# A vision-transformer block on one core: three more FFN units with 384-column down-products, and one gate spread moved ahead of a down-product

## The chip, the cores and the metric

The kernel runs as one program on one core of one Trainium2 chip. The metric is the device time of one execution in microseconds. Five engines matter, each with its own instruction queue that is worked off in order: PE (matrix products; its weight loads are listed as PEld), DVE (vector), ACT (activations), POOL (a second, slower elementwise engine) and SP (output transfers). They wait for each other with semaphores.

## The reference, cut to what matters

An image batch becomes 576 tokens of width 192. A token mixer (a long convolution done by a Fourier transform, gates, an output projection) is added to them. Then comes the part that is changed, a mixture of 8 experts over the layer-normalised tokens, in which every expert is computed and a token's two best are weighted:

```python
logits = jnp.einsum('bne,ef->bnf', x, router_w) + router_b
probs = jax.nn.softmax(logits, axis=-1)
topk_probs, topk_idx = jax.lax.top_k(probs, TOP_K)
...
gates = gates.at[jnp.arange(T)[:, None], flat_idx].add(flat_w)
out = jnp.zeros((T, E), dtype=x.dtype)
for e in range(NUM_EXPERTS):
    h = jax.nn.gelu(flat_x @ w1[e] + b1[e], approximate=False)
    y = h @ w2[e] + b2[e]
    out = out + y * gates[:, e:e + 1]
```

The result is the residual stream `h` plus this `out`. The hidden width is 8 x 288 = 2304.

## The kernel before, in words

**Precision.** Products are made of rounded high parts and the low parts that are left over. For the FFN's second matrix a product is high x high, high x low and low x high, summed in PSUM. So each activation needs a rounding copy (`high`, on ACT) and a subtraction that gives the low part (`low`, on DVE or POOL).

**Tokens.** The 576 tokens are five tiles: 0 to 3 with 128 tokens, 4 with 64. The FFN goes over them in two chunks (`CHUNKS`): chunk 0 is tiles 0 and 1 (256 columns), chunk 1 is tiles 2, 3 and 4 (320 columns). The 2304 hidden units are HC = 18 blocks of 128, so there are 36 steps, numbered i: 0 to 17 are chunk 0, 18 to 35 chunk 1. Two steps make a unit u = i // 2: units 0 to 8 are chunk 0, 9 to 17 chunk 1.

**A step.** PE computes `up(i)` (five matmuls into bank 6 or 7), ACT `gelu(i)` into a ring of five, ACT two steps later `high(i)`, then DVE or POOL `low(i)`. `POOLED` lists the steps whose `low` is POOL's: 18 to 33 before. `gelu(i)` waits for `low(i - 5)`.

**A unit.** PE's `down(u)` multiplies both steps of a unit with the second matrix, tile by tile. Its product comes in one of three shapes. Narrow: three matmuls of 192 columns per tile and step (L1263 to L1265). Wide: one matmul of 384 columns that gives high x high and high x low in two halves of a bank (L1260), and one of 192 (L1261); two matmuls in place of three, on the same columns. Stacked, for the 64-token tile 4: L1269, L1270, L1272. Before, wide is used for tiles 2 and 3 in units 9 to 13 (`UNITS <= u < NARROW`). DVE's `take(u)` then adds the product, times the gate of the unit's expert, to the residual stream in SBUF (L930): 192 columns per tile where it was narrow, both halves (384) where it was wide. The second halves gather in `h2_both[:, 1]`, and one addition (L960, the fold) puts them to the first once the last wide unit is taken. `down(u)` waits for `take(u - 2)`.

**The units whose experts are mixed.** In units 6 (chunk 0) and 15 (chunk 1), `REST` in the code, each hidden column has its own expert. There the gate is applied before `down`: PE's `spread` copies the gates over the partitions (L1223), DVE's `weigh` multiplies the activation with them (L905), and ACT's `high` then takes that product. The four steps are 12, 13, 30 and 31; the fourth spread and weigh belong to step 31. Spreads 2 and 3 write the upper part of banks 5 and 4, in which the stacked tile of the units has its products too.

**Router.** Chunk 0's router runs before the FFN. Chunk 1's runs inside it: PE's `logits(1)` (L1182 to L1185) after `down(5)`, DVE's `logits(1)` (L851 to L868), POOL's `exponentials(1)` (L439), DVE's `gate_values(1)` (L875 to L890), PE's `gates_across(1)` (L1198), which also waits for `take(9)`, DVE's `gates_down(1)` (L898).

**What sets the order.** No planner: each engine's queue is the order in which its block is written. The main loops of PE and DVE run over a count i, and offsets place the parts: PE does `up(i)` and, at even i from 6, `down((i - 6) / 2)`, so `down(5)` is at i = 16 and `down(13)` at i = 32; DVE does `take((i - 5) / 2)` at odd i from 5. A queue stands still at an instruction whose semaphore is not up, and all that is behind it stands too.

The five-matmul helper that every `up` goes through has the line L1054, the store of a finished tile L377 or L698.

Of the kernel before, what the change touches and what calls it, by code (L numbers as in the profile page):

```python
# [36 lines left out]
D = 192  # L37
# [16 lines left out]
HC = E * HID // 128  # L54
# [1 line left out]

UNITS = HC // 2
REST = 6
NARROW = 2 * UNITS - 4
POOLED = tuple(range(HC, 2 * HC - 2))  # L60
EXPERT = [u - (u > REST) for u in range(UNITS)]

GATE_COL = [(192, 128), (320, 128), (448, 128), (576, 128), (704, 64)]
# [49 lines left out]
def build(nc, xt, tokw, win, binx, rows128, rows65, rows108, late128, b2, w1, w2, c_sel, out):  # L113
# [3 lines left out]
    with ctx:  # L117
# [158 lines left out]
        def unit_bank(u, t):  # L276

            if stacks(t):
                return bank[4 + u % 2], 0
            if u >= UNITS:  # L280
                return bank[2 * (u % 2) + t - CHUNKS[-1][0]], 0
            return bank[u % 2], (t - CHUNKS[u // UNITS][0]) * D

        def low_made(i):

            if i in POOLED:
                return gml_pool, i - HC + 1
            return gml_done, i + 1 if i < HC else i + 1 - len(POOLED)

        def wide(u, t):  # L290

            return UNITS <= u < NARROW and not stacks(t)

        def spread_bank(r, w):

# [24 lines left out]
        def stacks(t):  # L320

            return 2 * TT[t][1] <= 128
# [58 lines left out]
        def _(pool):  # L381
# [105 lines left out]
            inverse_deviation(1, 3)  # L487
            inverse_deviation(1, 4)
            low_w1(5)
            exponentials(1)  # L490

            def low(i):

                c = steps[i][0]
                ts = CHUNKS[c]
                pool.wait_ge(gmh_done, i + 1)
                r = rest_of(i)
                whole = ge[:, i % GE_RING] if r is None else gm[:, r % 2]
                for run in (ts[:-1], ts[-1:]):
                    src = slice(high_cols(c, run[0]).start, high_cols(c, run[-1]).stop)  # L500
                    dst = slice(low_cols(c, run[0]).start, low_cols(c, run[-1]).stop)
                    last = g.tensor_tensor(gmhl[:, i % RING, dst], whole[:, src],  # L502
                                           gmhl[:, i % RING, src].bitcast(f32), ALU.subtract)
                last.then_inc(gml_pool, 1)

            for i in POOLED:
                low(i)

        @block.scalar
# [191 lines left out]
        def _(dve):  # L701
# [230 lines left out]
            def take(u):  # L932

                c = u // UNITS
                order = tile_order(c)
                dve.wait_ge(ghl_ready, 3 * c + 1)
                if u == UNITS:
                    dve.wait_ge(second_blank, 1)
                if u % UNITS:
                    dve.wait_ge(taken, taken_by(u - 1))  # L940
                if u == NARROW:
                    dve.wait_ge(folded, 1)
                for k, t in enumerate(order):
                    alone = unit_bank(u, order[-1])[0] is not unit_bank(u, t)[0]
                    if alone:
                        dve.wait_ge(unit_done, sum(len(CHUNKS[v // UNITS]) - 1 for v in range(u)) + k + 1)
                    else:
                        dve.wait_ge(down_done, u + 1)
                    op = take_tile(u, t, 0)
                    if stacked(u, t):  # L950
                        op.then_inc(half_taken, 1)
                    else:
                        op.then_inc(taken, 1)
                if stacked(u, order[0]):
                    dve.wait_ge(half_taken, u - UNITS + 1)
                    take_tile(u, order[0], 1).then_inc(taken, 1)
                if u == NARROW - 1:
                    full = slice(CHUNKS[-1][0], CHUNKS[-1][-1])
                    dve.wait_ge(taken, taken_by(u))
                    v.tensor_tensor(h2_s[:, full, :], h2_s[:, full, :], h2_both[:, 1, full, :], ALU.add).then_inc(folded, 1)  # L960

# [50 lines left out]
            logits(0)  # L1012

            for i in range(NS + TAKE_LAG):
                if i < NS and rest_of(i) in (0, 1, 2):
                    weigh(i)
                if i - 1 < NS and rest_of(i - 1) == 3:
                    weigh(i - 1)
                if i in LOW_STEPS:
                    low_w2(LOW_STEPS[i])  # L1020
                if i - TR2_LAG in LN2_STEPS:
                    cut(1, LN2_STEPS[i - TR2_LAG])
                if 1 <= i <= NS and i - 1 not in POOLED:
                    low(i - 1)
                if i == MERGE_STEP - 1:
                    residual(2)
                    residual(3)
                    residual(4)
                    gate_values(0)
                if i in LN2_STEPS:  # L1030
                    stats(1, (LN2_STEPS[i],), h2_s)
                if i + 1 in GATE_STEPS:
                    gates_down(GATE_STEPS[i + 1])
                if i == ROUTE_STEP - 1:
                    logits(1)
                if i == ROUTE_STEP + 4:
                    gate_values(1)
                if i >= TAKE_LAG and (i - TAKE_LAG) % 2 == 1:
                    take((i - TAKE_LAG) // 2)

        @block.tensor
        def _(pe):
# [183 lines left out]
            def down(u):  # L1226
# [6 lines left out]
                if u < 2:  # L1233
                    pe.wait_ge(y_done[u], 2)
                else:
                    pe.wait_ge(taken, taken_by(u - 2))
                if u == UNITS:
                    pe.wait_ge(dl_ready, 2)
                    pe.wait_ge(gm_done, 2)
                if u in (2 * UNITS - 5, 2 * UNITS - 4):  # L1240
                    pe.wait_ge(gm_done, u - 2 * UNITS + 8)
                if u == 2 * UNITS - 7:
# [4 lines left out]
                for t in tile_order(c):  # L1247
                    s, n = TT[t]
                    b, at = unit_bank(u, t)
                    acc, both = b[:n, at:at + D], b[:, at:at + D]  # L1250
                    opens = True
                    if k == REST:
                        width, rows = (2 * n, both) if stacked(u, t) else (n, acc)
                        mm(rows, gT[:, s:s + width], b2_hl[:, :], start=True, stop=False)
                        opens = False
                    for i in (2 * u, 2 * u + 1):
                        r, j, ends = i % RING, steps[i][1], i % 2 == 1
                        high, low = (gmhl[:, r, cols(c, t)] for cols in (high_cols, low_cols))
                        if wide(u, t):
                            mm(b[:n, :2 * D], high, w2_hl[:, j, :, :], start=opens, stop=False)  # L1260
                            last = mm(acc, low, w2_hl[:, j, 0, :], start=False, stop=ends)  # L1261
                        elif not stacked(u, t):
                            mm(acc, high, w2_hl[:, j, 0, :], start=opens, stop=False)  # L1263
                            mm(acc, high, w2_hl[:, j, 1, :], start=False, stop=False)  # L1264
                            last = mm(acc, low, w2_hl[:, j, 0, :], start=False, stop=ends)  # L1265
                        else:
                            stack = gmhl[:, r, high_cols(c, t).start:low_cols(c, t).stop]
                            if not ends:
                                mm(both, stack, w2_hl[:, j, 0, :], start=opens, stop=False)  # L1269
                            mm(acc, high, w2_hl[:, j, 1, :], start=False, stop=False)  # L1270
                            if ends:
                                last = mm(both, stack, w2_hl[:, j, 0, :], start=False, stop=True)  # L1272
                        opens = False
                    if t != tile_order(c)[-1]:
                        last.then_inc(unit_done, 1)
# [42 lines left out]
            for i in range(NS + DOWN_LAG):  # L1318
                if i < NS:
                    up(i)  # L1320
                if i == MERGE_STEP:
                    merge(2)
                    merge(3)
                    merge(4)
                if i in GATE_STEPS:
                    gates_across(GATE_STEPS[i])
                if i < NS and rest_of(i) in (0, 1):
                    spread(i)
                if i > DOWN_LAG and (i - DOWN_LAG) % 2:
                    down((i - DOWN_LAG) // 2)  # L1330
                if i < NS and rest_of(i) == 2:
                    spread(i)
                if i - 1 < NS and rest_of(i - 1) == 3:
                    spread(i - 1)
                if i - TR2_LAG in LN2_STEPS:
                    t = LN2_STEPS[i - TR2_LAG]
                    transpose(1, t, TR2_BANK[t], tr2_done)
                if i == ROUTE_STEP:
                    logits(1)
# [107 lines left out]
```

## Time and profile before

| | us |
|---|---|
| three runs | 103.39, 103.91, 104.5 (median 103.91) |
| profiled execution, its own time | 103.59 |
| its span, first to last instruction | 101.8 |
| outside the span | 1.8 |
| busy: PE, PEld, DVE, ACT, POOL | 96.0, 88.8, 75.3, 61.8, 59.1 |
| chain that ended last: PE, DVE, DMA | 67%, 18%, 5% of the span |

The trace is read as follows. A row of the timeline gives the start and the duration of an instruction in microseconds. A PE duration holds the whole way through the array, and the next matmul begins before it ends: what a matmul costs in a full queue is the distance between two starts, not its duration. Idle time stands in brackets behind a row, with what ended it. Rows that were merged (x2, x4) give the time from the first start to the last end. The granted clock was 1.00, full speed, from 54 us to the end.

### The profile page before, as it was taken

Reading aid. Unit: us, or ns where it says so; the run is one execution under the profiler, and the core shown is the slowest. Engines: PE = TensorE matmul, PEld = TensorE weight load, DVE = VectorE, ACT = ScalarE, POOL = GpSimd, SP = SyncE. Lnnn points to the kernel's source line nnn. Section 1 sums busy time; section 2 is a strip of 40 time slices with the busy share of each in tenths; the row PEclk is TensorE's granted clock in tenths of the full one; section 3 lists DMA queues with packets and bytes.
Section 4 is the critical chain, followed back from the end, with each engine's and each line's share of the span. In section 5 each row is a group of like instructions: output and inputs, shape, how many; then the busy total and the mean of one; then the engine's idle time right before and its main releaser. Section 6 shows DMA issues by size and latency. Waiting matters only on the chain.

```text
span 101.8 us, 2176 instructions
## 1 busy us (share of the span) xinstructions
PE 96.0 (94%) x726; PEld 88.8 (87%) x726; DVE 75.3 (74%) x223; ACT 61.8 (61%) x144; POOL 59.1 (58%) x88
## 2 busy tenths in 40 slices
PE   5999999999999999999999999999999999979980
PEld 2379987999998898879999999999998998969980
DVE  3008899989899918999997994996276668768790
ACT  0531499789988879947699853655544664266000
POOL 7934035377879589999469000595677465729000
DMA  2999999991000000000000000000110000000003
GB/s 22 363 410 408 319 374 394 395 387 57 0 0 3 6 0 0 0 3 6 0 0 0 0 6 0 3 0 0 37 40 6 0 0 3 0 0 0 0 6 97
DMA packets 4275, 8.52 MB, mean 84 GB/s; under 512 B 506, under 2 KB 1960, under 8 KB 4264
## 3 DMA queue, kind: packets, MB, share of 16 engines
q1 hardware_dynamic: 3654, 7.48, 20.7%
q10 hardware_dynamic: 578, 0.89, 2.4%
q8 instruction: 6, 0.10, 0.4%
q14 instruction: 5, 0.04, 0.2%
q0 software_dynamic: 32, 0.02, 0.1%
HBM read 7.94 MB, written 0.44 MB: 82 GB/s over the span
## 4 chain that ended last, share of the span: by engine, by line
PE 67%; DVE 18%; DMA 5%; issue 4%; ACT 2%; ACTq 0%; DVEq 0%
PE bank L1054 28%; PE bank L1265 6%; PE bank L1264 6%; PE bank L1263 6%; DMA tokw_s<-tokw 5%; PE bank L1153 4%; DVE h_both L930 3%; PE bank L1260 3%; DVE x_s L786 2%; DVE st L711 2%; PE bank L1261 1%; PE bank L1269 1%; PE bank L1270 1%; PE bank L1078 1%; DVE xtl L748 1%
## 5 line engine op out<-in xcount | busy, mean ns | idle before, releaser
L660 ACT ACTIVATE x_s<-bank,pk 128x256 f32<-128x256 f32 (+1 forms) x36 | 17.9, 497 | 18.6 <-PE bank L1054 18.4
L930 DVE SCALAR_TENSOR_TENSOR h_both<-bank,gt,h_both 128x192 f32<-128x192 f32 (+2 forms) x47 | 20.3, 455 | 7.9 <-PE bank L1272 4.7
L1054 PE MATMUL bank<-xth,w_h 128*128 128x256 f32 (+1 forms) x72 | 21.8, 309 | 0.1
L502 POOL TENSOR_TENSOR gmhl<-x_s,gmhl 128x256 fp32r<-128x256 f32 (+1 forms) x32 | 16.2, 540 | 9.1 <-ACT gmhl L674 9.0
L1054 PE MATMUL bank<-xtl,w_h 128*128 128x256 f32 (+1 forms) x72 | 20.2, 295 | 0.0
L674 ACT ACTIVATE gmhl<-x_s 128x256 fp32r<-128x256 f32 (+1 forms) x36 | 15.6, 437 | 1.4 <-DVE x_s L905 0.8
L1265 PE MATMUL bank<-w_hl,gmhl 128*128 128x192 f32 (+1 forms) x54 | 14.7, 273 | 0.0
L1264 PE MATMUL bank<-w_hl,gmhl 128*128 128x192 f32 (+1 forms) x54 | 14.7, 273 | 0.0
L1263 PE MATMUL bank<-w_hl,gmhl 128*128 128x192 f32 (+1 forms) x54 | 14.7, 271 | 0.0
L1054 PEld LDWEIGHTS bank<-xth,w_h 128*128 128x128 f32 x72 | 13.6, 188 | 0.9 <-ACT x_s L660 0.5
L1054 PEld LDWEIGHTS bank<-xtl,w_h 128*128 128x128 f32 x72 | 13.5, 188 | 0.0
L439 POOL TENSOR_TENSOR ex<-euler,dl 128x16 f32<-128x16 f32 (+1 forms) x2 | 7.1, 3549 | 8.7 <-DVE dl L856 8.7
L1078 PE MATMUL bank<-tokw_s,x_s 128*128 128x192 f32 (+1 forms) x60 | 10.8, 333 | 0.2 <-DMA tokw_s<-tokw 0.2
L1078 PEld LDWEIGHTS bank<-tokw_s,x_s 128*128 128x128 f32 (+1 forms) x60 | 9.4, 182 | 1.9 <-DMA x_s<-xt 1.4
L1054 PE MATMUL bank<-xth,w_l 128*128 128x256 f32 (+1 forms) x36 | 10.6, 294 | 0.0
L1265 PEld LDWEIGHTS bank<-w_hl,gmhl 128*128 128x128 f32 (+1 forms) x54 | 10.2, 190 | 0.0
L1264 PEld LDWEIGHTS bank<-w_hl,gmhl 128*128 128x128 f32 (+1 forms) x54 | 10.2, 189 | 0.0
L1263 PEld LDWEIGHTS bank<-w_hl,gmhl 128*128 128x128 f32 (+1 forms) x54 | 10.2, 189 | 0.0
L916 DVE TENSOR_TENSOR gmhl<-x_s,gmhl 128x256 fp32r<-128x256 f32 (+1 forms) x22 | 9.0, 425 | 1.1 <-ACT gmhl L674 1.0
L427 POOL TENSOR_TENSOR rs<-mv,minus_half 128x1 f32<-128x1 f32 (+1 forms) x7 | 4.8, 682 | 4.1 <-DVE mv L718 4.0
L1054 PEld LDWEIGHTS bank<-xth,w_l 128*128 128x128 f32 x36 | 6.8, 190 | 0.0
L1153 PE MATMUL bank<-pk,x_s 108*128 108x72 f32 (+1 forms) x64 | 6.3, 250 | 0.1
(157 smaller groups left out, 240.6 us busy)
## 6 DMA issues: line engine op xcount, KB each, us to landing
stage<-w SPq DMA_DIRECT2D x6, 384.0 KB, 9.8
stage<-w SPq DMA_DIRECT2D x6, 288.0 KB, 12.1
x_s<-xt SPq DMA_DIRECT2D x3, 384.0 KB, 6.3
win_s<-win SPq DMA_DIRECT2D x1, 768.0 KB, 8.1
x_s<-xt SPq DMA_DIRECT2D x3, 192.0 KB, 4.6
tokw_s<-tokw ACTq DMA_DIRECT2D x1, 384.0 KB, 4.9
tokw_s<-tokw ACTq DMA_DIRECT2D x1, 288.0 KB, 3.9
out<-h_both SPq DMA_DIRECT2D x3, 96.0 KB, 1.7
```

The costliest lines, as they stand in the source:

```text
L439: g.tensor_tensor(ex[:, w, :], powers_of, dl[:, w, :], ALU.pow).then_inc(exp_done, 1)
L502: last = g.tensor_tensor(gmhl[:, i % RING, dst], whole[:, src], gmhl[:, i % RING, src].bitcast(f32), ALU.subtract)
L660: nc.scalar.activation(ge[:, i % GE_RING, :w], bank[6 + i % 2][:, :w], ACT.Gelu, bias=par_s[:, P_B1 + j:P_B1 + j + 1]).then_inc(gelu_done, 1)
L674: nc.scalar.activation(gmhl[:, i % RING, :w], src, ACT.Copy).then_inc(gmh_done, 1)
L916: last = v.tensor_tensor(gmhl[:, i % RING, dst], whole[:, src], gmhl[:, i % RING, src].bitcast(f32), ALU.subtract)
L930: return v.scalar_tensor_tensor(acc, src, gt[:n, t, e:e + 1], acc, ALU.mult, ALU.add)
L1054: last = mm(dst, a, b, start=start and k == 0, stop=stop and k == len(terms) - 1)
L1078: last = mm(bank[t % 2][:n, :D], x_s[:, KP * s + k * n:KP * s + (k + 1) * n], tokw_s[:, k, :], start=k == 0, stop=k == KP - 1)
L1153: last = mm(bank[k][:d1 - d0, g * PTOK:(g + 1) * PTOK], p_s[part][:, h * PAIRS // 2 + g, d0:d1], inv_s[:, part, :], start=part == 0, stop= ...
L1263: mm(acc, high, w2_hl[:, j, 0, :], start=opens, stop=False)
L1264: mm(acc, high, w2_hl[:, j, 1, :], start=False, stop=False)
L1265: last = mm(acc, low, w2_hl[:, j, 0, :], start=False, stop=ends)
```

## The change

1. Units 5, 6 and 7 become wide in both tiles of chunk 0 (`WIDE`). Their products, and those of unit 8, lie one tile to a bank (`unit_bank`), so units 5 and 7 write banks 2 and 3, in which spreads 0 and 1 stood: `down(5)` now waits for the second weigh, a wait that unit 9 had. In unit 6 the matmul with the bias comes behind the first wide one.
2. The takes of units 5 to 7 are of 384 columns, and a second fold (L962 after) follows unit 7's.
3. `low` of steps 10 to 13 goes from DVE to POOL, in front of `exponentials(1)`.
4. DVE's `take(5)` is written ahead of `logits(1)`.
5. The fourth spread is one place further up in PE's queue, ahead of `down(13)`, and the fourth weigh ahead of `take(13)` on DVE.

```diff
-NARROW = 2 * UNITS - 4
-POOLED = tuple(range(HC, 2 * HC - 2))
+WIDE = tuple(range(UNITS - 4, UNITS - 1)) + tuple(range(UNITS, 2 * UNITS - 4))
+FOLDED = (UNITS - 2, 2 * UNITS - 5)
+POOLED = tuple(range(HC - 8, HC - 4)) + tuple(range(HC, 2 * HC - 2))
...
-            if u >= UNITS:
-                return bank[2 * (u % 2) + t - CHUNKS[-1][0]], 0
-            return bank[u % 2], (t - CHUNKS[u // UNITS][0]) * D
+            k = t - CHUNKS[u // UNITS][0]
+            if u >= WIDE[0]:
+                return bank[2 * (u % 2) + k], 0
+            return bank[u % 2], k * D
...
-            return UNITS <= u < NARROW and not stacks(t)
+            return u in WIDE and not stacks(t)
...
-            exponentials(1)
...
             for i in POOLED:
+                if i == HC:
+                    exponentials(1)
                 low(i)
...
-                if u == NARROW:
-                    dve.wait_ge(folded, 1)
+                if u - 1 in FOLDED:
+                    dve.wait_ge(folded, c + 1)
...
-                if u == NARROW - 1:
-                    full = slice(CHUNKS[-1][0], CHUNKS[-1][-1])
+                if u in FOLDED:
+                    full = slice(CHUNKS[c][0], CHUNKS[c][1] + 1)
...
-                if i < NS and rest_of(i) in (0, 1, 2):
+                if i < NS and rest_of(i) is not None:
                     weigh(i)
-                if i - 1 < NS and rest_of(i - 1) == 3:
-                    weigh(i - 1)
...
-                if i == ROUTE_STEP - 1:
-                    logits(1)
                 if i == ROUTE_STEP + 4:
                     gate_values(1)
                 if i >= TAKE_LAG and (i - TAKE_LAG) % 2 == 1:
                     take((i - TAKE_LAG) // 2)
+                if i == ROUTE_STEP - 1:
+                    logits(1)
...
+                if u == WIDE[0]:
+                    pe.wait_ge(gm_done, 2)
                 if u == UNITS:
                     pe.wait_ge(dl_ready, 2)
-                    pe.wait_ge(gm_done, 2)
...
-                    if k == REST:
+                    if k == REST and not wide(u, t):
...
                             mm(b[:n, :2 * D], high, w2_hl[:, j, :, :], start=opens, stop=False)
+                            if k == REST and opens:
+                                mm(acc, gT[:, s:s + n], b2_hl[:, :], start=False, stop=False)
...
+                if i - 1 < NS and rest_of(i - 1) == 3:
+                    spread(i - 1)
                 if i > DOWN_LAG and (i - DOWN_LAG) % 2:
                     down((i - DOWN_LAG) // 2)
                 if i < NS and rest_of(i) == 2:
                     spread(i)
-                if i - 1 < NS and rest_of(i - 1) == 3:
-                    spread(i - 1)
```

PE's queue around the fourth spread (L1223, into bank 4). Before, it follows the last matmul of `down(13)` (L1261, bank 3) and precedes `up(33)`:

```order
L1261 MATMUL bank3<-w2_hl,gmhl 128x192
L1223 MATMUL bank4<-gT,sel_r 128x320
L1054 MATMUL bank7<-xth,w1_h 128x320
L1054 MATMUL bank7<-xth,w1_l 128x320
L1054 MATMUL bank7<-xtl,w1_h 128x320
```

After the change, it stands between the last matmul of `up(32)` and the stacked tile of `down(13)`:

```order
L1054 MATMUL bank6<-xth,w1_h 128x320
L1054 MATMUL bank6<-xtl,w1_h 128x320
L1223 MATMUL bank4<-gT,sel_r 128x320
L1272 MATMUL bank5<-w2_hl,gmhl 128x192
L1273 MATMUL bank5<-w2_hl,gmhl 64x192 x2
L1275 MATMUL bank5<-w2_hl,gmhl 128x192
L1261 MATMUL bank2<-w2_hl,gmhl 128x384
```

So the spread has moved up past the whole of `down(13)`.

DVE's queue at the same place. Before: the end of `take(12)` (bank 4), the third weigh (L905, from bank 5), the four parts of `take(13)`, the fold, the fourth weigh (from bank 4), the start of `take(14)`:

```order
L930 SCALAR_TENSOR_TENSOR h2_both<-bank4,gt,h2_both 64x192
L905 TENSOR_TENSOR x_s<-bank5,x_s 128x320
L930 SCALAR_TENSOR_TENSOR h2_both<-bank5,gt,h2_both 64x192
L930 SCALAR_TENSOR_TENSOR h2_both<-bank2,gt,h2_both 128x2x192
L930 SCALAR_TENSOR_TENSOR h2_both<-bank3,gt,h2_both 128x2x192
L930 SCALAR_TENSOR_TENSOR h2_both<-bank5,gt,h2_both 64x192
L960 TENSOR_TENSOR h2_both<-h2_both 128x384
L905 TENSOR_TENSOR x_s<-bank4,x_s 128x320
L930 SCALAR_TENSOR_TENSOR h2_both<-bank4,gt,h2_both 64x192
```

After the change:

```order
L932 SCALAR_TENSOR_TENSOR h2_both<-bank4,gt,h2_both 64x192
L907 TENSOR_TENSOR x_s<-bank5,x_s 128x320
L907 TENSOR_TENSOR x_s<-bank4,x_s 128x320
L932 SCALAR_TENSOR_TENSOR h2_both<-bank5,gt,h2_both 64x192
L932 SCALAR_TENSOR_TENSOR h2_both<-bank2,gt,h2_both 128x2x192
L932 SCALAR_TENSOR_TENSOR h2_both<-bank3,gt,h2_both 128x2x192
L932 SCALAR_TENSOR_TENSOR h2_both<-bank5,gt,h2_both 64x192
L962 TENSOR_TENSOR h2_both<-h2_both 128x384
L932 SCALAR_TENSOR_TENSOR h2_both<-bank4,gt,h2_both 64x192
```

The fourth weigh has moved up past `take(13)` and the fold.

DVE's queue around chunk 1's router. Before, the last rows of `logits(1)` and then `take(5)` (two of 192 columns, bank 1), a low part of w2 (L753) and `low(15)`, `low(16)`:

```order
L859 MAX_INDEX ix<-mx,lg 128x8 x3
L862 CAST ixf<-ix 128x6
L865 TENSOR_TENSOR m1<-pk128,ixf 128x24
L866 TENSOR_TENSOR m2<-pk128,ixf 128x24
L868 TENSOR_TENSOR mk<-m1,m2 128x24
L930 SCALAR_TENSOR_TENSOR h2_both<-bank1,gt,h2_both 128x192 x2
L753 TENSOR_TENSOR w2_hl<-stage2,w2_hl 128x3x192
L916 TENSOR_TENSOR gmhl<-x_s,gmhl 128x256 x2
```

After the change, the first rows of `logits(1)` (L853) with what stands ahead of them, `low(14)` and `take(5)` from banks 2 and 3:

```order
L755 TENSOR_TENSOR w2_hl<-stage2,w2_hl 128x3x192
L918 TENSOR_TENSOR gmhl<-x_s,gmhl 128x256
L932 SCALAR_TENSOR_TENSOR h2_both<-bank2,gt,h2_both 128x2x192
L932 SCALAR_TENSOR_TENSOR h2_both<-bank3,gt,h2_both 128x2x192
L853 TENSOR_TENSOR lg<-bank5,pk128 128x16
L853 TENSOR_TENSOR lg<-bank5,pk128 64x8
L853 TENSOR_TENSOR lg<-bank5,lg 128x16
L853 TENSOR_TENSOR lg<-bank5,lg 64x8
```

`take(5)` has moved up past the whole of `logits(1)`, and is twice as wide.

## Rows read from the trace of the kernel before

**Rows 1.** Busy time by stretch, all engines; (x) is the instruction count.
```profile
54.00:86.10 32.10, 32.10 (x253) 31.47 (x252) 23.31 (x73) 18.41 (x49) 17.29 (x26) 1.00 0.02 8
62.00:73.50 11.50, 11.50 (x96) 11.50 (x95) 7.64 (x37) 5.54 (x14) 7.23 (x7) 1.00 0.00 2
86.10:90.60 4.50, 3.63 (x26) 3.25 (x24) 3.24 (x7) 1.85 (x6) 2.01 (x4) 1.00 0.00 0
90.60:98.90 8.30, 8.30 (x74) 8.15 (x74) 6.51 (x18) 2.91 (x7) 3.16 (x6) 1.00 0.01 2
```

**Rows 2.** Timeline of PE, 85.9 to 90.6 us: start, duration, line, [idle before].
```profile
85.98 0.31 PE L1054 MATMUL bank<-xtl,w_h 128*128 128x320 f32 x1
86.42 0.33 PE L1269 MATMUL bank<-w_hl,gmhl 128*128 128x192 f32 x1
88.02 0.33 PE L1223 MATMUL bank<-gT,sel_r 128*128 128x320 f32 x1
89.51 0.31 PE L1054 MATMUL bank<-xtl,w_h 128*128 128x320 f32 x1
90.55 0.33 PE L1269 MATMUL bank<-w_hl,gmhl 128*128 128x192 f32 x1 [0.73 <-DVE x_s L905]
```

**Rows 3.** Timeline of DVE, 83.6 to 90 us.
```profile
83.64 2.12 DVE L930 SCALAR_TENSOR_TENSOR h_both<-bank,gt,h_both 64x192 f32<-64x192 f32 x4 [0.90 <-PE bank L1272]
85.78 0.49 DVE L905 TENSOR_TENSOR x_s<-bank,x_s 128x320 f32<-128x320 f32 x1
87.17 2.12 DVE L930 SCALAR_TENSOR_TENSOR h_both<-bank,gt,h_both 64x192 f32<-64x192 f32 x4 [0.90 <-PE bank L1272]
89.32 0.56 DVE L960 TENSOR_TENSOR h_both<-h_both 128x384 f32<-128x384 f32 x1
89.91 0.49 DVE L905 TENSOR_TENSOR x_s<-bank,x_s 128x320 f32<-128x320 f32 x1
```

**Rows 4.** Timeline of PE, unit 5 (narrow, to L1182) and unit 9 (wide, to L1054).
```profile
60.91 0.25 PE L1263 MATMUL bank<-w_hl,gmhl 128*128 128x192 f32 x1
62.23 0.20 PE L1182 MATMUL bank<-rw_hl,xth 128*128 128x16 f32 x1
...
73.72 0.36 PE L1260 MATMUL bank<-w_hl,gmhl 128*128 128x384 f32 x1
74.87 0.33 PE L1054 MATMUL bank<-xth,w_h 128*128 128x320 f32 x1
```

**Rows 5.** Groups by line and shape: count, busy us, mean ns, idle before.
```profile
L930 DVE SCALAR_TENSOR_TENSOR h_both<-bank,gt,h_both 128x192 f32<-128x192 f32 x22 | 8.3, 408 | 2.4 <-PE bank L1265 2.2
L930 DVE SCALAR_TENSOR_TENSOR h_both<-bank,gt,h_both 128x384 f32<-128x384 f32 x10 | 6.0, 617 | 0.3
L502 POOL TENSOR_TENSOR gmhl<-x_s,gmhl 128x256 fp32r<-128x256 f32 x16 | 11.9, 742 | 9.1 <-ACT gmhl L674 9.0
```

**Rows 6.** Timeline of POOL, 62 to 72 us.
```profile
64.67 4.18 POOL L439 TENSOR_TENSOR ex<-euler,dl 128x24 f32<-128x24 f32 x1 [8.54 <-DVE dl L856]
```

**Rows 7.** Timeline of DVE, 62 to 66 us.
```profile
62.01 0.42 DVE L916 TENSOR_TENSOR gmhl<-x_s,gmhl 128x256 fp32r<-128x256 f32 x1 [0.25 <-ACT gmhl L674]
63.52 0.24 DVE L851 TENSOR_TENSOR lg<-bank,pk 128x16 f32<-128x16 f32 x2 [1.09 <-PE bank L1185]
```

**Rows 8.** Timeline of ACT, 85 to 87 us: the GELU of step 31.
```profile
85.59 0.53 ACT L660 ACTIVATE x_s<-bank,pk 128x320 f32<-128x320 f32 x1 [1.50 <-PE bank L1054]
```

**Rows 9.** Timelines of DVE (`take(9)`) and PE (`gates_across(1)`).
```profile
74.02 2.11 DVE L930 SCALAR_TENSOR_TENSOR h_both<-bank,gt,h_both 64x192 f32<-64x192 f32 x4 [1.12 <-PE bank L1272]
...
76.35 0.55 PE L1198 MATMUL bank<-pk,ghl 128*48 128x128 f32 x3
```

**Rows 10.** The same gate product (L882) for chunk 0 and chunk 1, on DVE.
```profile
46.98 1.21 DVE L882 TENSOR_TENSOR gt<-em,re 128x16 f32<-128x16 f32 x1
...
70.49 0.18 DVE L882 TENSOR_TENSOR gt<-em,re 128x24 f32<-128x24 f32 x1
```

**Rows 11.** POOL beside the first of them.
```profile
45.19 2.97 POOL L410 TENSOR_TENSOR w_hl<-stage,w_hl 128x576 fp32r<-128x576 f32 x2
```

More of the change, by code:

```diff
@@ L279, in unit_bank @@
                 return bank[4 + u % 2], 0
-            if u >= UNITS:
-                return bank[2 * (u % 2) + t - CHUNKS[-1][0]], 0
-            return bank[u % 2], (t - CHUNKS[u // UNITS][0]) * D
+            k = t - CHUNKS[u // UNITS][0]
+            if u >= WIDE[0]:
+                return bank[2 * (u % 2) + k], 0
+            return bank[u % 2], k * D
         def low_made(i):
-            if i in POOLED:
-                return gml_pool, i - HC + 1
-            return gml_done, i + 1 if i < HC else i + 1 - len(POOLED)
+            made = POOLED if i in POOLED else tuple(k for k in range(NS) if k not in POOLED)
+            return gml_pool if i in POOLED else gml_done, made.index(i) + 1
         def wide(u, t):
-            return UNITS <= u < NARROW and not stacks(t)
+            return u in WIDE and not stacks(t)
         def spread_bank(r, w):
@@ L498, in low @@
                 whole = ge[:, i % GE_RING] if r is None else gm[:, r % 2]
-                for run in (ts[:-1], ts[-1:]):
+                for run in ((ts[:-1], ts[-1:]) if stacks(ts[-1]) else (ts,)):
                     src = slice(high_cols(c, run[0]).start, high_cols(c, run[-1]).stop)
@@ L936, in take @@
                 dve.wait_ge(ghl_ready, 3 * c + 1)
-                if u == UNITS:
+                if u == WIDE[0]:
                     dve.wait_ge(second_blank, 1)
@@ L1236, in down @@
                     pe.wait_ge(taken, taken_by(u - 2))
+                if u == WIDE[0]:
+                    pe.wait_ge(gm_done, 2)
                 if u == UNITS:
                     pe.wait_ge(dl_ready, 2)
-                    pe.wait_ge(gm_done, 2)
                 if u in (2 * UNITS - 5, 2 * UNITS - 4):
```

## The prediction, made before the changed kernel ran

> **What bounds the kernel now.** I read the busy time by stretch first. From 54.00 to 86.10 us PE is busy 32.10 of 32.10 us, DVE 23.31, ACT 18.41, POOL 17.29 [rows 1]: in that stretch only PE's own work can be shortened. From 86.10 to 90.60 PE is busy only 3.63 of 4.50, and from 90.60 to 98.90 again 8.30 of 8.30 [rows 1]. So the part of the kernel that the change touches is a full PE queue with one hole in it. After the last matmuls only the last take and the output transfer follow, which the change doesn't touch.
>
> Next I read the timeline of PE around the hole. From 88.02 to 89.51 stand eleven 320-column matmuls, the spread and two `up`, 0.149 us from start to start. `up(32)` issues its last at 85.98, so PE is free at 86.13. `down(13)` starts at 86.42: it had to wait 0.29. `up(34)` issues its last at 89.51, so PE is free at 89.66; `down(14)` starts at 90.55, a wait of 0.89, of which the row counts the 0.73 after the modelled end, and it names L905, a weigh, as the releaser [rows 2].
>
> Why that weigh is late stands in DVE's timeline. `take(12)` runs 83.64 to 85.76, the third weigh to 86.27 (it ends the first wait), then DVE idles 0.90 us for `down(13)`, then come `take(13)` to 89.29, the fold to 89.88, and only then the fourth weigh, 89.91 to 90.40 [rows 3]. `down(14)` needs it because its stacked product goes into bank 4, where the fourth spread's result lies until it is weighed. So 2.12 us of take and 0.56 us of fold stand in front of a 0.49 us instruction on which PE waits.
>
> **Term 1: three units become wide.** Unit 5 takes from 60.91 to 62.23 on PE, twelve matmuls of 192 columns, 1.32 us. The same two tiles of unit 9, wide, take from 73.72 to 74.87, 1.15 us [rows 4]. The matmuls are of the same shapes (128 rows, 128 weights, 384 and 192 columns), so this price is seen, not supposed. Saved per unit: 1.32 - 1.15 = 0.17. Units 6 and 7 have the same twelve; unit 6's two bias matmuls remain and only change places. Three units: **0.51 us**, all on PE, in the stretch in which PE never idles. The bounds are 0 and what dropping four matmuls of twelve would give if the 384 columns cost no more than 192: 4 x 0.11 = 0.44 a unit, 1.3 in all. I take the 0.51, from the row of the same shape.
>
> What must hide for it to count. PE now needs everything up to 0.51 us sooner.
> - DVE loses four low parts, and gains six takes of 0.617 in place of 0.408 us [rows 5], 6 x 0.21 = 1.25, and a fold of 0.56, as the other fold [rows 3]. The bias unit's take has no 384-column row of its own kind; I put it at 0.617 too, at worst. In the stretch 62.00 to 73.50 DVE is busy 7.64 of 11.50 [rows 1], so some 9.5 us would be used of the 11.0 that are left of it (11.50 less the 0.51). It is cover, with 1.5 us to spare.
> - `take(5)` now stands ahead of the router. The router's first instruction waited 1.09 us for PE's logits and began at 63.52; `low(14)` ended at 62.43 [rows 7]. Two takes of 0.617 fit from 62.4 to 63.6, while PE's logits come 0.17 sooner, so the router starts within 0.1 us of where it did.
> - POOL gains four low parts of 0.742 [rows 5], 3.0 us, in the 8.54 us that it idled before the exponentials [rows 6]. The units that need them are two steps behind, so nothing waits.
> - `down(5)` waits for the second weigh. That weigh has fewer low parts ahead of it on DVE than before, and PE passes its spread a whole unit earlier; I count nothing.
>
> **Term 2: the fourth spread and weigh sooner.** Counted from the trace's own times, the spread is now issued at 86.13 instead of 88.02. It waits for `take(12)`, done at 85.76. Its 0.15 us on PE fall into the 0.29 in which PE waited for the third weigh anyway, so `down(13)` still starts at 86.42, and the 0.15 behind it are gone. The GELU of step 31 ends at 86.12 [rows 8]. The spread, 0.33 long, ends at about 86.46; a hand-over takes 0.15 us (third weigh's end, 86.27, to `down(13)`, 86.42), so the fourth weigh runs from 86.6 to 87.1. DVE idled until 87.17 [rows 3], so `take(13)` is not moved. PE then runs `down(13)`, 1.60 us from 86.42, and ten matmuls of two `up`, 1.49, and is free at 89.51. The weigh was what came last for `down(14)`, so its other needs were met before. From 90.55 to 89.51: **1.04 us** (0.89 of wait and the 0.15). The bounds: 0 if another wait takes its place, and 1.04, since the first wait of 0.29 has another cause, `take(12)`.
>
> What is late next there? `take(14)` waits for the fold, which ends at 89.88 as before, while the first product of unit 14 comes some 0.75 us after 89.51 (87.17 less 86.42 at `down(13)`), at 90.26: 0.38 us of room. High and low part of step 31 come earlier with the weigh. The rest of the tail is PE without a hole [rows 1] and what PE starts.
>
> **Sum.** 0.51 + 1.04 = 1.55 us. The profiled execution took 103.59 us (span 101.8): 102.04. The median of the three runs is 103.91, 0.32 above it, which gives 102.36. I forecast **102.2**, between them. A difference of 1%, some 1.04 us, is about what a measurement of this kernel can tell from no change.
>
> **Where a rule speaks against it.** The gate product of chunk 0, 16 elements a partition, took 1.21 us on DVE, that of chunk 1, 24 elements, 0.18 [rows 10]; beside the first, POOL was working on two long subtractions in SBUF, 45.19 to 48.16 [rows 11]. So DVE and POOL can hold each other up, by up to 1.03 us for one instruction here. The change adds POOL work, and moves the fold and the gate values next to POOL's low parts of steps 18 to 20. The Trainium skill says so too ("SBUF — State Buffer", section "Who interferes with whom"): a DVE instruction with two SBUF inputs contends with a GpSimd instruction that reads SBUF, and whichever comes second is blocked until the first is done. By that rule the forecast would lose what rival 3 below works out from rows; the trace agrees in this one pair of rows, and what decides is whether the overlaps fall on a path.
>
> **Rivals.**
> 1. *The wide units give nothing in chunk 0.* For it: something other than PE may set the pace once PE is 0.5 us quicker, for example ACT. Against: ACT is busy 18.41 of 32.10 [rows 1]. Only term 2 is left: 103.59 - 1.04 = 102.55. Chance 0.13.
> 2. *The wait at `down(14)` comes back under another name*, say because the fourth weigh, behind its spread, runs into `take(13)` and pushes fold and `take(14)`. The room is 0.07 us at the weigh and 0.38 at the fold. Only term 1 is left: 103.1. Chance 0.12.
> 3. *DVE falls behind between the router and `gates_across(1)`.* PE's `gates_across(1)` waits for `take(9)`, which ended at 76.13, 0.22 before PE began it at 76.35 [rows 9]; it is the first place where a late DVE stops PE, one for one. The first 1.5 us of extra delay are the idle time worked out above. Fold, two gate products and one subtraction each held up for one low part on POOL (0.742) make 3.0: PE would stop for 1.5 less the 0.2, the gain would shrink to about 0.3, 103.3. Chance 0.08. If more of the router's and low parts' instructions are held up, at 1.03 each, the point from which the kernel is **slower** is a backlog of 1.5 + 0.2 + 1.55 = 3.25 us, four such instructions; with five, 5.2 us, it is 1.9 slower: 105.5. Against it: POOL was busy 7.23 of the 11.50 us there before, too, and DVE's 37 instructions took 7.64 together [rows 1], 0.21 each. Chance 0.06.
>
> That the change doesn't do what it says is excluded for term 2 by the written order; for term 1 it is rival 1.
>
> **How the numbers follow.** The forecast has 0.61. The predicted time is its own. The range is 101.4 to 103.5: below, the forecast from the fast side of the runs (103.39 - 1.55 = 101.8) with 0.4 for what the removed wait may bring beyond; above, rival 2 and the milder half of rival 3 at the level of the median (103.91 - 0.51 = 103.4). What is left out is the slower case and half of the scatter, under 2 in 10. Faster by over 1%: most of the forecast (0.58) and half of rival 1 (0.07), 0.65. Within 1%: the rest of these, rival 2 and the milder rival 3, 0.27. Slower: 0.06 and a little scatter, 0.08.
>
> **What would show it.** Right: units 5 and 7 take 1.15 us on PE; the fourth spread stands before `down(13)`; DVE's two weighs follow each other near 86 us less 0.5; no idle time before `down(14)`; span near 100.2. Wrong: idle time of PE ahead of `gates_across(1)`, a matmul of units 5 to 9 that waits for DVE, a fourth weigh that ends after `down(13)`'s stacked product, or DVE's fold and gate products several times as long as 0.56 and 0.18.

## The result, and the profile after

The changed kernel takes 102.33 us (median of 20 runs, 101.7 to 103.55), the kernel before 103.92 (20 runs, 103.39 to 104.9). The ratio is 0.9837, with a 95% interval of 0.9809 to 0.9864. Of 103.92 us that is 1.69 us less, between 1.4 and 2.0; the two medians are 1.59 apart. Runs that lie more than 1.5% above the fastest of their kernel, one of these 20, are left out of the ratio. The forecast was 102.2, a gain of 1.55.

The profiled execution took 102.28 us with a span of 100.5. Before it was 101.8, so the spans differ by 1.3 only. The two executions reached chunk 0's router on PE at 39.28 and at 38.90 us: 0.38 of the difference arose where the kernels are the same. So stretches of the FFN are compared, from one start on PE to another.

First the busy time by stretch of the changed kernel (busy us of PE, PEld, DVE, ACT, POOL; then clock, DMA share, GB/s), against [rows 1]:

```profile
54.00:85.60 31.60, 31.60 (x242) 31.06 (x242) 24.75 (x72) 18.50 (x49) 20.53 (x30) 1.00 0.02 8
62.00:73.00 11.00, 11.00 (x87) 11.00 (x86) 10.19 (x38) 5.61 (x15) 7.67 (x8) 1.00 0.00 1
85.60:89.00 3.40, 3.40 (x25) 3.17 (x24) 2.90 (x6) 1.67 (x5) 2.00 (x4) 1.00 0.00 0
89.00:97.60 8.60, 8.60 (x78) 8.43 (x76) 7.19 (x20) 3.26 (x8) 3.15 (x6) 1.00 0.01 2
```

The hole that PE had from 86.1 to 90.6 is gone: 3.40 of 3.40. In the second row, DVE is now busy 10.19 of 11.00 us, where it was 7.64 of 11.50. That is more than the 9.5 that the forecast counted.

Unit 5 and unit 7 on PE, each from its first matmul to the first of what follows, against [rows 4]:

```profile
61.29 0.33 PE L1261 MATMUL bank<-w_hl,gmhl 128*128 128x384 f32 x1
61.46 0.25 PE L1264 MATMUL bank<-w_hl,gmhl 128*128 128x192 f32 x1
...
62.41 0.20 PE L1182 MATMUL bank<-rw_hl,xth 128*128 128x16 f32 x1
...
67.72 0.33 PE L1261 MATMUL bank<-w_hl,gmhl 128*128 128x384 f32 x1
68.84 0.33 PE L1054 MATMUL bank<-xth,w_h 128*128 128x320 f32 x1
```

Each takes 1.12 us, where unit 5 took 1.32. Then PE around units 13 and 14, against [rows 2]:

```profile
85.76 0.31 PE L1054 MATMUL bank<-xtl,w_h 128*128 128x320 f32 x1
85.91 0.30 PE L1223 MATMUL bank<-gT,sel_r 128*128 128x320 f32 x1
86.21 0.33 PE L1272 MATMUL bank<-w_hl,gmhl 128*128 128x192 f32 x1
...
89.16 0.31 PE L1054 MATMUL bank<-xtl,w_h 128*128 128x320 f32 x1
89.30 0.25 PE L1272 MATMUL bank<-w_hl,gmhl 128*128 128x192 f32 x1
89.39 0.34 PE L1273 MATMUL bank<-w_hl,gmhl 128*64 128x192 f32 x2
```

The spread (L1223) follows the last matmul of `up(32)` without a gap; 0.15 us of the old wait are left behind it. `down(14)` (the second L1272) starts 0.14 us after the matmul before it: it waits for nothing. From `down(13)` to `down(14)` pass 3.09 us; before, 4.13. DVE at the same place, against [rows 3]:

```profile
83.42 2.12 DVE L932 SCALAR_TENSOR_TENSOR h_both<-bank,gt,h_both 64x192 f32<-64x192 f32 x4 [0.90 <-PE bank L1275]
85.57 0.49 DVE L907 TENSOR_TENSOR x_s<-bank,x_s 128x320 f32<-128x320 f32 x1
86.32 0.49 DVE L907 TENSOR_TENSOR x_s<-bank,x_s 128x320 f32<-128x320 f32 x1 [0.26 <-PE bank L1223]
86.96 2.12 DVE L932 SCALAR_TENSOR_TENSOR h_both<-bank,gt,h_both 64x192 f32<-64x192 f32 x4
89.12 0.56 DVE L962 TENSOR_TENSOR h_both<-h_both 128x384 f32<-128x384 f32 x1
89.98 0.41 DVE L932 SCALAR_TENSOR_TENSOR h_both<-bank,gt,h_both 64x192 f32<-64x192 f32 x1 [0.30 <-PE bank L1275]
```

The fourth weigh sits in what was idle time between the third and `take(13)`: it waits 0.26 us for its spread and ends at 86.81, 0.15 ahead of the take. The fold ends at 89.68, and `take(14)` still idles 0.30 for PE.

Last, DVE and POOL between the router and `take(9)`, against [rows 10]. These rows are of DVE:

```profile
69.74 0.70 DVE L962 TENSOR_TENSOR h_both<-h_both 128x384 f32<-128x384 f32 x1
70.85 0.67 DVE L884 TENSOR_TENSOR gt<-em,re 128x24 f32<-128x24 f32 x1
71.80 0.73 DVE L892 TENSOR_TENSOR ghl<-gt,ghl 128x48 f32<-128x48 f32 x1
73.77 2.15 DVE L932 SCALAR_TENSOR_TENSOR h_both<-bank,gt,h_both 64x192 f32<-64x192 f32 x4 [0.59 <-PE bank L1275]
```

And these of POOL, the low parts of steps 18 and 19:

```profile
69.01 1.02 POOL L502 TENSOR_TENSOR gmhl<-x_s,gmhl 128x256 fp32r<-128x256 f32 x2
70.75 0.73 POOL L502 TENSOR_TENSOR gmhl<-x_s,gmhl 128x256 fp32r<-128x256 f32 x1 [0.72 <-ACT gmhl L676]
```

The gate product (L884) takes 0.67 us instead of 0.18. It ends at 71.52, just behind POOL's subtraction, which ends at 71.48. The fold of 0.70 instead of 0.56 began beside POOL's, which ended at 70.03. L892, the product behind the gate product, takes 0.73 us; before, as L890, it took 0.21:

```profile
70.94 0.21 DVE L890 TENSOR_TENSOR ghl<-gt,ghl 128x48 f32<-128x48 f32 x1
```

The Trainium skill's rule ("SBUF — State Buffer", "Who interferes with whom") is that a DVE instruction with two SBUF inputs contends with a GpSimd instruction (GpSimd is POOL) that reads SBUF. These three rows agree with it; beside POOL's exponentials nothing of the kind was seen (last section). All three lost about 1.1 us (0.14, 0.49 and 0.52), and 0.59 of idle time was left ahead of `take(9)`.

### The profile page after: what moved, and what is told of

It reads as the page before. It is cut to its first block, busy times and chain, and to the rows that moved or that the text cites. A ratio compares the mean times of both kernels' runs of the same rounds, so it can differ in the third digit from the quotient of the medians.

```text
span 100.5 us, 2155 instructions
## 1 busy us (share of the span) xinstructions
PE 95.6 (95%) x714; PEld 89.0 (89%) x714; DVE 76.8 (76%) x220; ACT 61.6 (61%) x144; POOL 62.1 (62%) x92
## 4 chain that ended last, share of the span: by engine, by line
PE 77%; DVE 15%; issue 3%; ACT 2%; DVEq 0%
PE bank L1054 31%; PE bank L1261 6%; PE bank L1268 5%; PE bank L1267 5%; PE bank L1266 5%; PE bank L1153 4%; PE bank L1060 4%; PE bank L1078 3%; PE bank L1264 3%; DVE x_s L788 2%; DVE st L713 2%; PE bank L1273 1%; DVE xtl L750 1%; DVE h_s L725 1%; PE bank L1272 1%
## 5 line engine op out<-in xcount | busy, mean ns | idle before, releaser
L502 POOL TENSOR_TENSOR gmhl<-x_s,gmhl 128x256 fp32r<-128x256 f32 (+1 forms) x36 | 19.1, 558 | 10.8 <-ACT gmhl L676 10.8
L932 DVE SCALAR_TENSOR_TENSOR h_both<-bank,gt,h_both 128x192 f32<-128x192 f32 (+2 forms) x47 | 21.1, 472 | 5.5 <-PE bank L1275 2.7
L1054 PE MATMUL bank<-xth,w_h 128*128 128x256 f32 (+1 forms) x72 | 21.8, 309 | 0.1
L1054 PE MATMUL bank<-xtl,w_h 128*128 128x256 f32 (+1 forms) x72 | 20.1, 295 | 0.0
L1054 PEld LDWEIGHTS bank<-xth,w_h 128*128 128x128 f32 x72 | 13.6, 188 | 0.9 <-ACT x_s L662 0.5
L1054 PEld LDWEIGHTS bank<-xtl,w_h 128*128 128x128 f32 x72 | 13.5, 188 | 0.0
L1268 PE MATMUL bank<-w_hl,gmhl 128*128 128x192 f32 (+1 forms) x42 | 11.5, 273 | 0.0
L1267 PE MATMUL bank<-w_hl,gmhl 128*128 128x192 f32 (+1 forms) x42 | 11.5, 273 | 0.0
L1266 PE MATMUL bank<-w_hl,gmhl 128*128 128x192 f32 (+1 forms) x42 | 11.4, 272 | 0.0
L1078 PEld LDWEIGHTS bank<-tokw_s,x_s 128*128 128x128 f32 (+1 forms) x60 | 10.2, 193 | 1.3 <-DMA x_s<-xt 0.9
L1054 PE MATMUL bank<-xth,w_l 128*128 128x256 f32 (+1 forms) x36 | 10.6, 295 | 0.0
L1261 PE MATMUL bank<-w_hl,gmhl 128*128 128x384 f32 x32 | 9.8, 357 | 0.0
L918 DVE TENSOR_TENSOR gmhl<-x_s,gmhl 128x256 fp32r<-128x256 f32 (+1 forms) x18 | 7.5, 432 | 1.3 <-ACT gmhl L676 1.2
L1264 PE MATMUL bank<-w_hl,gmhl 128*128 128x192 f32 x32 | 8.1, 252 | 0.0
L1268 PEld LDWEIGHTS bank<-w_hl,gmhl 128*128 128x128 f32 (+1 forms) x42 | 7.9, 189 | 0.0
L1266 PEld LDWEIGHTS bank<-w_hl,gmhl 128*128 128x128 f32 (+1 forms) x42 | 7.9, 189 | 0.0
L1267 PEld LDWEIGHTS bank<-w_hl,gmhl 128*128 128x128 f32 (+1 forms) x42 | 7.9, 189 | 0.0
```

The costliest lines, as they stand in the source:

```text
L918: last = v.tensor_tensor(gmhl[:, i % RING, dst], whole[:, src], gmhl[:, i % RING, src].bitcast(f32), ALU.subtract)
L932: return v.scalar_tensor_tensor(acc, src, gt[:n, t, e:e + 1], acc, ALU.mult, ALU.add)
L1054: last = mm(dst, a, b, start=start and k == 0, stop=stop and k == len(terms) - 1)
L1078: last = mm(bank[t % 2][:n, :D], x_s[:, KP * s + k * n:KP * s + (k + 1) * n], tokw_s[:, k, :], start=k == 0, stop=k == KP - 1)
```

## The experiments

All ratios are to the kernel before, run beside the experiment; the intervals are 95%. The table gives, from each profile, the time on PE from the start of one unit's `down` to that of another. There the scatter of the early part of the kernel doesn't enter, and a stretch that the edits leave alone agrees within 0.02 us from trace to trace. Time differences of 0.5% or less can't be told from the ratios alone; where theories lie that close, the stretches decide.

| kernel | unit 5 to 9 | 9 to 13 | 13 to 14 | 14 to last matmul | ratio (interval) |
|---|---|---|---|---|---|
| before | 12.43 | 13.08 | 4.13 | 8.10 | 1 |
| changed | 11.84 | 13.08 | 3.09 | 8.02 | 0.9837 (0.9809 to 0.9864) |
| spread only | 12.43 | 13.09 | 3.09 | 8.03 | 0.9879 (0.9831 to 0.9927) |
| wide only | 11.84 | 13.09 | 4.13 | 8.10 | 0.9932 (0.9894 to 0.9970) |
| low parts on DVE | 11.83 | 13.08 | 3.10 | 8.02 | 0.9879 (0.9831 to 0.9927) |
| router first | 12.29 | 13.08 | 3.09 | 8.03 | 0.9893 (0.9847 to 0.9939) |
| DVE backlog | 11.84 | 14.37 | 3.09 | 8.02 | 0.9985 (0.9943 to 1.0026) |
| more wide units | 11.64 | 13.08 | 3.09 | 7.83 | 0.9788 (0.9740 to 0.9836) |
| changed, beside these two | 11.83 | 13.09 | 3.09 | 8.02 | 0.9831 (0.9784 to 0.9879) |
| low parts on DVE, again | 11.84 | 13.08 | 3.09 | 8.02 | 0.9836 (0.9791 to 0.9880) |
| changed, beside that | 11.83 | 13.08 | 3.10 | 8.02 | 0.9834 (0.9778 to 0.9890) |

**The spread alone.** To the kernel before:

```diff
+                if i - 1 < NS and rest_of(i - 1) == 3:
+                    spread(i - 1)
                 if i > DOWN_LAG and (i - DOWN_LAG) % 2:
                     down((i - DOWN_LAG) // 2)
...
-                if i < NS and rest_of(i) in (0, 1, 2):
+                if i < NS and rest_of(i) is not None:
                     weigh(i)
```

> The kernel before with the fourth spread and the fourth weigh moved ahead, and nothing else. My theory (two terms that add up): the 0.89 us wait ahead of down(14) is gone and the spread's 0.15 us fall into the wait ahead of down(13), so 1.04 us less than before: 102.9 against 103.9, ratio 0.990; in the trace down(13) to down(14) takes 3.09 us instead of 4.13, and units 5 to 9 are as before. Rival (the move pays only together with the wide units, or most of the gain is theirs): less than 0.4 us, ratio above 0.996.

Measured: 102.79 us, ratio 0.9879. The row below shows no idle time of PE from 85 to 90 us; the wait is gone without any wide unit in chunk 0, and only the columns "13 to 14" and "14 to last" moved.

```profile
85.00:90.00 5.00, 5.00 (x36) 4.78 (x35) 4.39 (x10) 2.20 (x6) 2.88 (x6) 1.00 0.00 0
```

**The wide units alone.** The changed kernel with the same lines put back.

> The changed kernel with the fourth spread and weigh put back where they were. My theory: the wide units' gain alone, 0.51 us by the forecast and 0.59 by the changed kernel's trace (start of unit 5 to start of unit 9 in 11.84 us instead of 12.43): 103.3 to 103.4, ratio 0.994 to 0.995; the wait of 0.89 us ahead of down(14) is there again. Rival (the wide units give nothing, the wait takes it back): 103.9, ratio 1.000.

Measured: 103.36 us, ratio 0.9932. Only "unit 5 to 9" moved, by 0.59, and PE's timeline has the old wait again, with the fourth weigh named:

```profile
89.29 0.31 PE L1056 MATMUL bank<-xtl,w_h 128*128 128x320 f32 x1
90.33 0.33 PE L1274 MATMUL bank<-w_hl,gmhl 128*128 128x192 f32 x1 [0.74 <-DVE x_s L907]
```

The two parts act in different stretches and add up: 0.59 + 1.04 + 0.08 = 1.71, the 1.69 of the ratio.

**The low parts back on DVE.** To the changed kernel, twice:

```diff
-POOLED = tuple(range(HC - 8, HC - 4)) + tuple(range(HC, 2 * HC - 2))
+POOLED = tuple(range(HC, 2 * HC - 2))
```

> The changed kernel with the low parts of steps 10 to 13 back on DVE. My theory: they end before the router, where DVE idles 1.32 us ahead of take(4), and PE sets the pace, so nothing changes: 102.3, ratio to the kernel before 0.984, no idle PE between 54 and 89 us. Rival (the move to POOL is what lets DVE carry the wider takes): DVE is 1.4 us short near 60 us and 0.3 us or more comes back, 102.6 or above, ratio 0.987 or above.

Measured: 102.76 us, 0.9879, which tells neither theory from the other. From unit 5 on the trace is that of the changed kernel, but ahead of it the profile has this (busy time by stretch):

```profile
36.00:40.00 4.00, 3.82 (x34) 3.71 (x33) 2.09 (x6) 3.33 (x8) 3.61 (x7) 1.00 0.00 0
40.00:42.00 2.00, 2.00 (x12) 2.00 (x11) 1.90 (x10) 1.17 (x4) 1.92 (x2) 0.50 0.00 0
42.00:44.00 2.00, 2.00 (x13) 2.00 (x13) 1.77 (x11) 1.92 (x5) 1.82 (x2) 0.65 0.01 4
```

The granted clock is 0.50 from 40 us, 1.2 GHz instead of 2.4, and is back at full speed by 44. The part from `logits(0)` to `logits(1)` on PE took 24.06 us instead of 23.13. So it was run again, beside the changed kernel:

> The low parts of steps 10 to 13 back on DVE once more, since the first profile of it had a stretch near 43 us, long before these steps, in which PE ran slowly. My theory: that stretch has nothing to do with the low parts; its ratio to the kernel before is that of the changed kernel run beside it, 0.984, and unit 5 to unit 9 take 11.84 us again. Rival: the low parts on DVE cost 0.3 to 0.4 us whatever the clock does, ratio 0.988 again while the changed kernel has 0.984.

> The changed kernel, run beside the low parts on DVE: ratio to the kernel before 0.984 by both theories.

Measured: 102.27 us and ratio 0.9836, beside 101.95 and 0.9834. The medians are 0.32 apart and the ratios equal, so the times leave the rival's 0.3 us open; the traces close it. From the start of `down(0)` to that of `down(5)`, the stretch in which DVE does those low parts, PE takes 14.05 and 14.04 us with them on DVE and 14.03 in the changed kernel, and from unit 5 on the columns are equal. So the move to POOL is worth nothing here.

The second profile has the stretch at 1.2 GHz too, again from about 40 to 43 us. The eleven traces have the same PE instructions there, and the other nine had full speed. No difference in PE's work ahead of it was found, so the cause stays open. The low parts on DVE are not needed for a lower clock: the mean granted clock was 0.977 to 0.983, as in these two profiles (0.983), in 10 of the 45 runs of the kernel before that stood beside the experiments, with spans of 102.6 to 102.9 us where the others had 101.5 to 102.4, and in 3 of 32 runs of the changed kernel. Where in those runs the clock fell is not on record.

**The router ahead of `take(5)`.** To the changed kernel:

```diff
+                if i == ROUTE_STEP - 1:
+                    logits(1)
...
                 if i >= TAKE_LAG and (i - TAKE_LAG) % 2 == 1:
                     take((i - TAKE_LAG) // 2)
-                if i == ROUTE_STEP - 1:
-                    logits(1)
```

> The changed kernel with the router's logits back ahead of take(5) on DVE. My theory (the order matters now that the take is wide): the logits start when PE has them, as in the changed kernel, so nothing is won; take(5) runs 65.8 to 67.0, the low parts of w2 and of steps 15 and 16 come 1.1 us later, and down(7), which was reached at 67.72, waits 0.3 to 0.5 us for them: 102.7, ratio 0.988. Rival (there is cover enough, the order is worth nothing): 102.3, ratio 0.984.

Measured: 102.85 us, 0.9893 (0.9847 to 0.9939). That interval and the changed kernel's (0.9809 to 0.9864) overlap, so the trace decides: unit 5 to 9 takes 12.29 instead of 11.84 us. The cause is in DVE's and PE's timelines, `take(5)` and the low parts of steps 15 and 16 on DVE, then `up(20)`'s last matmul and unit 7's first on PE:

```profile
65.49 1.14 DVE L932 SCALAR_TENSOR_TENSOR h_both<-bank,gt,h_both 128x384 f32<-128x384 f32 x2
66.55 0.75 DVE L755 TENSOR_TENSOR w_hl<-stage,w_hl 128x576 fp32r<-128x576 f32 x1
67.22 0.76 DVE L918 TENSOR_TENSOR gmhl<-x_s,gmhl 128x256 fp32r<-128x256 f32 x2
```

```profile
67.22 0.30 PE L1054 MATMUL bank<-xtl,w_h 128*128 128x320 f32 x1
67.74 0.41 PE L1261 MATMUL bank<-w_hl,gmhl 128*128 128x384 f32 x1 [0.22 <-ACT gmhl L676]
```

PE was free at 67.37 and waited 0.37 us. The row names ACT's copy, but ACT had rounded step 15 at 64.37 to 64.78; what came last is the low part of step 15 on DVE, which began at 67.22. So the order does matter with wide takes: of the 0.59 us, 0.45 would be lost.

**A backlog on DVE.** To the changed kernel, behind `take(8)`; the tensors are no longer read:

```diff
+                if i == ROUTE_STEP + 5:
+                    v.memset(h_s[:, :, :], 0.0)
+                    v.memset(zs_b[64:128, :, :], 0.0)
+                    v.memset(xt32[:, 0, :], 0.0)
```

> The changed kernel with about 2.0 us of useless DVE work (three fills of tensors that nobody reads any more, 2112 elements a partition) between take(8) and take(9). My theory (rival 3 of the prediction, with what the changed kernel's trace shows): DVE idles 0.59 us ahead of take(9), and take(9) ends 0.07 us before gates_across(1) could have to wait; what is beyond that stops PE one for one: 2.0 less 0.66, some 1.35 us longer than the changed kernel, 103.7, ratio to the kernel before 0.997, and an idle PE ahead of gates_across(1) and nowhere else. Rival (the queues have more cover than that, or the later idle of DVE takes it back): less than 0.5 us, 102.8 or below.

Measured: 103.81 us, 0.9985 (0.9943 to 1.0026), most of the gain lost. The last fill ended at 75.34, `take(9)` at 77.03, and PE stood still at `gates_across(1)`, here L1202:

```profile
74.80 0.54 DVE L1041 MEMSET xt<- 128x576 f32 x1 [0.17 <-issue]
75.25 1.78 DVE L932 SCALAR_TENSOR_TENSOR h_both<-bank,gt,h_both 64x192 f32<-64x192 f32 x4
```

```profile
75.74 0.31 PE L1058 MATMUL bank<-xtl,w_h 128*128 128x320 f32 x1
77.18 0.55 PE L1202 MATMUL bank<-pk,ghl 128*48 128x128 f32 x3 [1.13 <-DVE h_both L932]
```

77.18 less 75.89, where PE was free, is 1.29 us, and unit 9 to 13 takes 1.29 more than in the changed kernel, all of it kept to the end. So rival 3 of the prediction names the right place; the changed kernel stays some 0.6 us short of it.

**More wide units.** To the changed kernel, in its core:

```diff
-WIDE = tuple(range(UNITS - 4, UNITS - 1)) + tuple(range(UNITS, 2 * UNITS - 4))
-FOLDED = (UNITS - 2, 2 * UNITS - 5)
-POOLED = tuple(range(HC - 8, HC - 4)) + tuple(range(HC, 2 * HC - 2))
+WIDE = tuple(range(UNITS - 5, 2 * UNITS - 3))
+FOLDED = (UNITS + 1, 2 * UNITS - 4)
+POOLED = tuple(range(HC - 8, HC - 4)) + tuple(range(HC, 2 * HC - 1))
...
                 pe.wait_ge(*low_made(2 * u + 1))
+                pe.wait_ge(*low_made(2 * u))
...
                 if u == WIDE[0]:
+                    pe.wait_ge(taken, taken_by(u - 1))
+                if u == UNITS - 4:
                     pe.wait_ge(gm_done, 2)
```

The first fold still adds chunk 0's tiles, now behind `take(10)`, and chunk 0's stores wait for it.

> The changed kernel with units 4, 8 and 14 wide too; the first fold is put behind take(10), where DVE idles, the second behind take(14), and the low part of step 34 goes to POOL to make room. My theory: each further wide unit gives what the three gave, 0.59 / 3 = 0.20 us of PE time, 0.6 in all: 101.7, ratio to the kernel before 0.978, with DVE still behind PE nowhere. Rival (DVE is full: three more pairs of 384-column takes are 1.25 us, and a unit that waits for a take loses what the matmuls gave): 102.3 or slower than the changed kernel, with an idle PE in chunk 0, ahead of gates_across(1) or ahead of down(17).

Measured: 101.62 us, ratio 0.9788, beside the changed kernel's 102.23 and 0.9831. Its median is the lowest of all; the intervals of the two ratios overlap, so again the trace decides. Unit 4 takes 1.13 us instead of 1.32; unit 8 shows in "unit 5 to 9" (0.20 less), unit 14 in "14 to last" (0.19 less). Together that is 0.58 us. PE has no idle time from 54 to 97 us. With the fold away from there, DVE's gate product is short again, and the room ahead of `take(9)` has grown:

```profile
69.93 0.18 DVE L886 TENSOR_TENSOR gt<-em,re 128x24 f32<-128x24 f32 x1
73.40 2.15 DVE L934 SCALAR_TENSOR_TENSOR h_both<-bank,gt,h_both 64x192 f32<-64x192 f32 x4 [1.27 <-PE bank L1281]
```

The comparison beside these two:

> The changed kernel once more, beside the other two on the same chip: ratio to the kernel before 0.984 by every theory; it is what the others are compared with.

It had 0.9831, as expected.

## Why the prediction was right, step by step

- **What bounds it**: right. A full PE queue with one hole; both parts of the gain are PE time, one shortened, one no longer waited. The sum of 1.55 was 0.16 short of the 1.71 that the stretches show. That 102.2 lies only 0.13 from the median is in part luck: the forecast was set between two levels of the kernel before, 0.32 apart.
- **Term 1**, 0.51 us: right in kind and 0.08 too small. The three units gave 0.59, 0.20 each, not 0.17. The row of unit 9 [rows 4] was of the same shapes but followed a stacked tile; behind `up`, the first 384-column matmul is followed by the next matmul after 0.17 us (61.29 to 61.46), where it was 0.20 there (73.72 to 73.92). Wide only shows this term alone.
- **What hides it**: right for POOL, the second weigh and the router's start, but DVE's cover was overrated. The 1.5 us to spare were 0.8 (11.00 less 10.19), since the fold and the gate values met POOL's low parts: that is the start of rival 3, and its first 1.1 us happened. The prediction had named this contention and its rows, but its sum of 9.5 us put it at nothing. One of its signs of being wrong came true with it, a gate product several times as long as 0.18 us. The forecast held because 0.59 of idle time were left ahead of `take(9)`, so PE didn't feel it; with some 0.7 us more of such delay it would have. The low parts on POOL were counted as free for PE, and they are.
- **Term 2**, 1.04 us: right to the hundredth, 4.13 to 3.09, by the mechanism given: the spread falls into the old wait, the weigh into DVE's idle time. Spread only shows it alone.
- **Missing** was a third term of 0.08 us: from `down(14)` to the last matmul 8.02 instead of 8.10. A `down` that starts without a wait is quicker in its first step: from its first matmul to the next 0.09 us, against 0.16 for the one that PE had waited ahead of. No run takes this first step alone; the rest of the 0.08 lies in steps too small to name. With the spread alone this stretch takes 8.03, with the wide units alone 8.10, so the term comes with the removed wait.
- **Rivals 1 and 2**: both fell, each by the experiment that left the other term out. **Rival 3** fell for this kernel and stands as a mechanism.

The rows of the kernel before that belong to the first steps, of unit 9 and of unit 14:

```profile
73.92 0.25 PE L1261 MATMUL bank<-w_hl,gmhl 128*128 128x192 f32 x1
...
90.71 0.34 PE L1270 MATMUL bank<-w_hl,gmhl 128*64 128x192 f32 x2
```

## What to carry to other kernels

Follow the releaser of a wait one queue further: here PE waited for a short DVE instruction that stood behind 2.7 us of work it didn't depend on, and moving it into idle time that the same queue had earlier paid more than the shorter matmuls. When work moves from a full engine to one with cover, name the first place where that cover is called in, and measure it with a deliberate backlog. Compare stretches between fixed instructions, not spans, when the effect is near 1%.

## What the runs showed of the hardware that was not expected

- Step by step, the narrow products cost 0.11 us per matmul of 192 columns, three of them 0.33; one of 384 and one of 192 took 0.28 (four such pairs in 1.12). From a matmul of 384 columns to the next matmul pass 0.17 to 0.20 us, less than two steps of 192.
- A DVE instruction with two inputs in SBUF beside POOL's subtraction ended only after POOL's did (0.67 us for 0.18 of work, 0.04 us behind POOL's end). Beside POOL's exponentials, 4.18 us long and with two inputs in SBUF as well, the router's small products kept their 0.18 us and two low parts together took 0.76. There the rule quoted above does not hold.
- In both profiles of one kernel, PE's clock was granted at 1.2 GHz for some 3 us, although PE had been busy 3.82 of the 4.00 us ahead of it, as it was in the traces that kept full speed. It cost 0.93 us in the first of them. Lower mean clocks stand in runs of other kernels too, so this is not shown to be that kernel's.
